# A gated delta-rule attention layer on eight cores: all short filters in 64-row tiles, beta moved into the inverse, the FFN bias in 128 rows, another load order and another instruction order

## The chip, the cores and the metric

The kernel runs on all 8 cores of one Trainium2 chip. Each core computes one of the 8 batch elements alone; nothing is exchanged. The metric is the device time of one execution in microseconds (us), that of the slowest core. A core has TensorE (PE) for matrix products, VectorE (DVE), ScalarE (ACT) and GpSimd (POOL) for the rest, and a queue (SP) that issues most transfers. Each engine works through its own list in order.

## The reference

Per batch element of 2048 tokens by 1024 channels, cut to what matters:

```python
mod = (silu(c) @ wmod).reshape(6, 1024)            # sa, ca, ga, sb, cb, gb
ga, gb = sign * maximum(abs, 0.25)                 # both bounded away from 0
h = layernorm(x) * (1 + ca) + sa
q, k, v = silu(conv4(h @ Wq)), silu(conv4(h @ Wk)), silu(conv4(h @ Wv))   # causal, 4 taps per channel, 4 heads of 256
beta = sigmoid(h @ Wb)
q, k = l2norm(q), l2norm(k)
# delta rule in chunks (the kernel takes 128 tokens for one)
A = (k * beta) @ k.T;  T = inv(eye + tril(A, -1));  u = T @ (v * beta);  w = T @ (k * beta)
u = u - w @ S;  o = q @ S + tril(q @ k.T) @ u;  S = S + k.T @ u
local = p0 * v + p1 * conv3(v) + p2 * conv31(v)    # p = softmax(gates)
o = g * o + (1 - g) * local
x = x + ga * (rmsnorm(o) @ Wo)
h = layernorm(x) * (1 + cb) + sb
x = x + gb * tanh(h @ W1 @ W2 @ W3 + bias)
```

## The kernel before

Each core goes through three stages, which overlap.

**The start.** The float32 weights come in 64 transfers of 512 KB, numbered 0 to 63 (`ld(j)` on SP), into seven small staging buffers and later four parts of `w1t_sb`; each is turned into bf16 by DVE or ACT (`cast(j)`), which frees the buffer for the transfer seven further on. Transfers 0 to 15 hold two of the three FFN weights. PE multiplies them (`w12(half, i)`, eight PSUM banks at once; half 0 takes transfers 3i to 3i+2 in step i, half 1 takes 12+i), DVE and ACT copy the eight banks (`ev12`), and PE multiplies by the third weight (`w3`, transfers 16 to 23). Between those products it makes the rows of the modulation (`rows`, transfers 24 to 39) and turns them into columns (`cols`). Then come the projections' weights, transfers 40 to 63. `firl` on SP loads the long filter once the last `w3` is done; `fir` on PE makes its spectra.

**The blocks.** Eight blocks of 256 tokens, two chunks of 128 each. For k, q and v: `proj` (4 steps of 4 matmuls for each of 4 banks), a copy into `z`, the four-tap filter as matmuls with diagonal matrices, `silu`. PE runs the filter in small tiles of its array. q uses 64 by 64 tiles, four at once, `conv64(k, b, P)`: 32 matmuls for one half of the channels, two banks. k uses 32 by 32 tiles, `conv16(k, b, M)`: 64 matmuls for one half, with all four banks held over both halves; v uses `conv8(k, b, R)`: 64 matmuls, eight tiles at once, two banks. The channels of the weights are permuted to suit the tile (`_tiled`).

Per chunk n: the Gram matrix `kkt`, the inverse in levels (`lv`, `n1`, `n2`, `m1`, `m2`, `fin` on PE, with a copy, a transpose and a spread on ACT and DVE between them), copied to `Tst` by `et`; v in time order (`vtr`, copied by `ev` into one of three buffers `vtm`); `vbss` on POOL, which multiplies v by beta and k's norm into the one buffer `vbs`; `ebs` on POOL, the difference of two chunks' v, for the part of the long filter that crosses chunks (`eb`, of which only rows 96 to 127 meet a coefficient that isn't 0); `spec`, `lg` for the long filter; and the recurrence `ks`, `y`, `su`, `qs`, `om`. `y` multiplies `Tst` by `vbs`. In the same time POOL loads and PE multiplies the other modulation vectors (`mld`, `mrow`), and the output weight and FFN weight are scaled.

**The output.** Per chunk: `wo` (16 matmuls of 512 columns), a second layer norm, `ff` (two halves of 8 matmuls with the FFN weight and one that adds the bias, the three rows of `brow3` times three rows of ones), tanh, the residual, the store. It starts when the last projection and filter are done (`over_blocks`), while the last chunks of the recurrence still run.

The order on each engine is written out call by call at the end of its section. A second table of bank numbers belongs to it: `ps.take` waits until the bank's last reader is done.

## Time and profile before

| | |
|---|---|
| time, 3 runs | 743.86 us median, 739.37 to 793.39 |
| profiled execution | 744.16 us, its span 742.6 us on core 6 (the others 723.3 to 736.9) |
| PE busy | 661.4 us (89%), 7595 matmuls and 7664 weight loads |
| DVE busy | 565.5 us (76%) |
| ACT busy | 417.6 us (56%) |
| POOL busy | 193.6 us (26%) |
| transfers | 105.45 MB |

PE's share counts matmuls whose ends are modelled and overlap, so 89% isn't its peak. The share is also a mean over the three stages: read the stage in which a change lies.

### The profile page before, as it was taken

The numbers are of one execution on the slowest core, as the hardware profiler recorded it, in microseconds if no ns is written. First come the engines' busy times: TensorE is split into PE (matmuls) and PEld (weight loads), VectorE is DVE, ScalarE is ACT, GpSimd is POOL, SyncE is SP. The second block draws the span as 40 slices with busy tenths as digits, with TensorE's granted clock in tenths as the row PEclk, the third lists the DMA queues.
The fourth block names the chain that finished last, engine by engine and source line by source line (L and its number), as shares of the span: only waits on it lengthen the run. The fifth ranks groups of instructions, "written<-read, shape, count | busy, mean of one in ns | idle before, by whom it ended". The sixth has DMA issues, their size and how long they took to land.

```text
span 742.6 us, 22378 instructions; the slowest of 8 cores (723.3 to 742.6 us)
## 1 busy us (share of the span) xinstructions
PE 661.4 (89%) x7595; PEld 442.8 (60%) x7664; DVE 565.5 (76%) x1554; ACT 417.6 (56%) x906; POOL 193.6 (26%) x167
## 2 busy tenths in 40 slices
PE   0668998997998799999989988999978999999896
PEld 0223454586776677778768866778854645446342
DVE  2874443476789759887987988799856999979885
ACT  0362232456688667886866677666655465525522
POOL 0000000033254543535412223423405220142210
PEclk9979998699999989999999999999988999999998
DMA  8999969757274543865752434261268656953564
GB/s 238 303 320 310 301 201 294 151 104 129 33 144 72 94 78 74 102 143 73 143 88 86 83 93 74 45 87 30 83 177 180 177 112 160 191 164 101 120 179 141
DMA packets 121508, 105.45 MB, mean 142 GB/s; under 512 B 68926, under 2 KB 102261, under 8 KB 121014
## 3 DMA queue, kind: packets, MB, share of 16 engines
q1 hardware_dynamic: 98150, 89.29, 47.1%
q0 software_dynamic: 20944, 10.53, 11.5%
q10 hardware_dynamic: 2304, 4.20, 1.6%
q8 instruction: 65, 1.06, 0.6%
q14 instruction: 45, 0.37, 0.2%
HBM read 79.38 MB, written 18.89 MB: 132 GB/s over the span
## 4 chain that ended last, share of the span: by engine, by line
PE 76%; DMA 10%; issue 5%; DVE 4%; SPq 2%; ACT 1%; DVEq 0%; ACTq 0%; POOLq 0%
PE ps L579 18%; PE ps L838 8%; PE ps L828 8%; PE ps L507 4%; PE ps L494 3%; DMA mst<-wmod 3%; PE ps L759 3%; DMA kst<-w 2%; PE ps L535 2%; PE ps L617 2%; PE ps L751 2%; DMA y<-firlT 2%; PE ps L735 2%; PE ps L777 2%; PE ps L808 2%
## 5 line engine op out<-in xcount | busy, mean ns | idle before, releaser
L579 PE MATMUL ps<-h,wv_sb 128*128 128x256 bf16 x512 | 77.3, 275 | 3.3 <-issue 2.9
L579 PE MATMUL ps<-h,wk_sb 128*128 128x256 bf16 x512 | 79.2, 281 | 0.7 <-issue 0.6
L579 PE MATMUL ps<-h,wq_sb 128*128 128x256 bf16 x512 | 78.0, 277 | 0.5 <-DVE y L1484 0.3
L2047 POOL TENSOR_SCALAR vbs<-vtm,gt 128x256 bf16<-128x256 bf16 x64 | 61.1, 968 | 66.2 <-PE ps L800 41.1
L838 PE MATMUL ps<-wq_sb,h 128*128 128x512 bf16 x250 | 61.5, 386 | 2.7 <-DMA h<-xn 2.4
L828 PE MATMUL ps<-wk_sb,ofm 128*128 128x512 bf16 x249 | 61.7, 390 | 1.9 <-DMA ofm<-o_d 1.3
L494 PE MATMUL ps<-w1t_sb,w_sb 128*128 128x512 bf16 x126 | 34.8, 441 | 28.8 <-DVE w1t_sb L1046 16.9
L579 PEld LDWEIGHTS ps<-h,wk_sb 128*128 128x128 bf16 x512 | 46.9, 100 | 18.3 <-issue 10.9
L579 PEld LDWEIGHTS ps<-h,wv_sb 128*128 128x128 bf16 x512 | 47.6, 98 | 13.4 <-issue 4.7
L579 PEld LDWEIGHTS ps<-h,wq_sb 128*128 128x128 bf16 x512 | 48.6, 99 | 9.0 <-issue 1.9
L1406 DVE TENSOR_TENSOR E<-NN,cb_sb 128x512 bf16<-128x512 bf16 x112 | 47.8, 434 | 2.1 <-PE ps L687 1.5
L1887 ACT ACTIVATE th<-ps 128x512 f32<-128x512 f32 x32 | 19.0, 594 | 52.7 <-PE ps L840 51.5
L2038 POOL TENSOR_TENSOR eb<-vtm 128x1024 bf16<-128x1024 bf16 x16 | 34.0, 2125 | 55.1 <-ACT vtm L1837 54.9
L2031 POOL TENSOR_TENSOR gt<-gt,cf_sb 128x8 f32<-128x8 f32 x16 | 27.3, 1708 | 66.9 <-DVE gt L1380 66.9
L494 PEld LDWEIGHTS ps<-w1t_sb,w_sb 128*128 128x128 bf16 x128 | 13.8, 110 | 49.3 <-issue 39.0
L838 PEld LDWEIGHTS ps<-wq_sb,h 128*128 128x128 bf16 x256 | 24.1, 99 | 31.3 <-issue 6.2
L828 PEld LDWEIGHTS ps<-wk_sb,ofm 128*128 128x128 bf16 x256 | 24.7, 100 | 29.2 <-issue 5.7
L1521 DVE TENSOR_TENSOR S<-S,ps 128x512 bf16<-128x512 bf16 x56 | 37.7, 678 | 2.8 <-PE ps L808 2.4
L2058 POOL TENSOR_TENSOR bst<-bst,cf_sb 128x1 f32<-128x1 f32 x16 | 10.6, 661 | 105.7 <-DVE bst L1563 105.7
L2025 POOL TENSOR_TENSOR lnst<-lnst,cf_sb 128x2 f32<-128x2 f32 x8 | 5.8, 730 | 114.4 <-DVE lnst L1289 114.4
L1863 ACT ACTIVATE osq<-ob 128x256 bf16<-128x256 f32 x64 | 26.7, 417 | 12.8 <-DVE ob L1530 10.8
L507 PE MATMUL ps<-w_sb,w12t 128*128 128x512 bf16 x124 | 29.9, 393 | 3.6 <-ACT w12t L1050 3.2
(245 smaller groups left out, 1756.8 us busy)
## 6 DMA issues: line engine op xcount, KB each, us to landing
xs<-x SPq DMA_DIRECT2D x16, 512.0 KB, 5.9
mst<-wmod POOLq DMA_DIRECT2D x16, 512.0 KB, 6.0
...
w1t_sb<-wv SPq DMA_DIRECT2D x8, 512.0 KB, 11.4
...
```

Of the source, the lines that this page charges most:

```text
L494: mm = e.matmul(ps.view("w12", half, j), w2_sb[:, 1024 * g + 128 * j:1024 * g + 128 * (j + 1)], w1t_sb[:, 1024 * g + 512 * half:1024 * g + ...
L507: mm = e.matmul(bk, w12t[:, 1024 * g + 128 * c:1024 * g + 128 * (c + 1)], w3_sb[:, 1024 * g + 512 * half:1024 * g + 512 * half + 512], sta ...
L579: mm = e.matmul(bk[:, 256 * i:256 * (i + 1)], wsb[k][:, 2048 * p + 256 * g + 128 * i:2048 * p + 256 * g + 128 * (i + 1)], hb[b % 2][:, 256 ...
L759: mm = e.matmul(bk, C(mat), half_of(y, half), start=(i == 0), stop=(i == 2))
L828: mm = e.matmul(bk, ofm[n % NOF][:, 128 * g:128 * (g + 1)], wk_sb[:, 1024 * g + 512 * half:1024 * g + 512 * half + 512], start=(g == 0), s ...
L838: e.matmul(bk, h2[n % 3][:, 128 * g:128 * (g + 1)], wq_sb[:, 1024 * g + 512 * half:1024 * g + 512 * half + 512], start=(g == 0), stop=False)
L1406: return e.tensor_tensor(inv_bufs[n % 2][2][:, 512 * j:512 * (j + 1)].rearrange("p (h b t) -> p h b t", h=4, b=4), src.unsqueeze(2).broadc ...
L1521: e.tensor_tensor(half_of(S, h), half_of(S, h), ps.view("su", n, h), ALU.add).then_inc(ps.free("su", n, h), 1)
L1863: e.activation(osq[:], head(ob, h), AF.Square, accum_out=ost[:, h:h + 1]).then_inc(s_nsq, 1)
L2031: e.tensor_tensor(gt[b % 2][:, o + 16:o + 24], gt[b % 2][:, o:o + 8], cf[:, 0:8], ALU.pow).then_inc(s_np, 1)
L2038: e.tensor_tensor(eb[:], vtm[(n - 1) % 3][:], vtm[n % 3][:], ALU.subtract).then_inc(s_eb, 1)
L2047: last = e.tensor_scalar(head(vbs, h), head(vtm[n % 3], h), gt[b % 2][:, 184 + 4 * c + h:185 + 4 * c + h], None, ALU.mult)
```

## The change

**The filters.** k and v use `conv64` as q does; `conv16` and `conv8` are gone. A call covers half of the channels, takes two banks and has 32 matmuls. Over the kernel, 2048 matmuls on 32 rows become 1024 on 64 rows, and as many weight loads. `silu` of k can start after the first half.

**Beta.** `vbss` is gone. `et`, which was a plain copy of the inverse, multiplies it by beta and k's norm (broadcast on DVE, four calls on ACT), and `y` takes `vtm` itself. `xe` takes another factor, made once per block by the new `nb3` on DVE. There are four `vtm` buffers, not three.

**The difference.** `ebs` moves from POOL to DVE and computes rows 96 to 127 alone; `eb` is zeroed once.

**The bias.** `brow3` has 128 rows, zeroed by POOL (`bzero`, which waits for `over_blocks`) but for the three that are loaded; the bias matmul takes all 128.

**The orders** of all five lists are new, among them that of the first transfers, which now go by number.

```diff
-CONV_TILE = {"k": 32, "q": 64, "v": 32}
+CONV_TILE = {"k": 64, "q": 64, "v": 64}
...
-        vtm = [sb("vtm%d" % i, 1024) for i in range(3)]
-        vbs = sb("vbs", 1024)
+        vtm = [sb("vtm%d" % i, 1024) for i in range(4)]
...
-            brow3 = B("brow3", 1024, BF16, 3)
+            brow3 = B("brow3", 1024)
...
             def y(n, p, bank):
-                pe.wait_ge(s_vb, n + 1)
+                pe.wait_ge(s_ev, 4 * n + 4)
...
-                terms = [vbs, Xb] if n else [vbs]
+                terms = [vtm[n % 4], Xb] if n else [vtm[n % 4]]
...
-                e.matmul(bk, cb[0:3, CB["ones3"]:CB["ones3"] + 128], brow3[:, 512 * half:512 * (half + 1)],
+                e.matmul(bk, C("ones3"), brow3[:, 512 * half:512 * (half + 1)],
                          start=False, stop=True).then_inc(s_f, 1)
...
-            w12(0, 0, 0, 1, 2, 3, 4, 5, 6, 7); w12(0, 1); w12(0, 2); w12(0, 3); w12(1, 0, 7, 4, 2, 3, 1, 5, 0, 6)
+            w12(0, 0, 0, 1, 2, 3, 4, 5, 6, 7); w12(0, 1); w12(0, 2); w12(0, 3); w12(1, 0, 0, 4, 3, 6, 7, 2, 1, 5)
...
+            def nb3(b):
+                g = gt[b % 2]
+                v.wait_ge(s_np, 2 * b + 1)
+                e.tensor_scalar(g[:, 192:200], g[:, 168:176], -1.0, None, ALU.mult).then_inc(s_nb, 1)
...
+            def et(n):
+                e.tensor_tensor(v4(Tst[n % 2][:]), v4(ps.view("fin", n)),
+                                gt[n // 2 % 2][:, 184 + 4 * (n % 2):188 + 4 * (n % 2)].unsqueeze(2).broadcast_to([128, 4, 128]),
+                                ALU.mult).then_inc(ps.free("fin", n), 1)
...
+            def ebs(n):
+                v.wait_ge(s_vz, 1)
+                v.wait_ge(s_ev, 4 * n + 4)
+                if n:
+                    v.wait_ge(s_xf_mm, 6 * n)
+                e.tensor_tensor(eb[96:128, :], vtm[(n - 1) % 4][96:128, :], vtm[n % 4][96:128, :], ALU.subtract).then_inc(s_eb, 1)
...
-                a.wait_ge(s_conv[k], {"k": 2 * b + 2, "q": 2 * b + p // 2 + 1, "v": 2 * b + p // 2 + 1}[k])
+                a.wait_ge(s_conv[k], 2 * b + p // 2 + 1)
...
+                for h in range(4):
+                    last = e.mul(hx(Tst[n % 2], h), hx(ps.view("fin", n), h), gt[n // 2 % 2][:, o + h:o + h + 1])
+                last.then_inc(ps.free("fin", n), 1)
...
+            def bzero():
+                over_blocks(g)
+                e.memset(brow3[:], 0.0).then_inc(s_vz, 1)
```

The first place is SP's list at the very start. `w2` and `w1t` are the first two FFN weights, `x` is the input of the layer norm, the small ones are constants. Before:

```order
L2082 DMA h1<-w2 128x1024
L2082 DMA h0<-w2 128x1024
L2082 DMA z_k<-w2 128x1024
L2082 DMA z_q<-w1t 128x2x512
L2082 DMA kst1<-w2 128x1024
L2082 DMA kst0<-w1t 128x2x512
L2082 DMA z_v<-w2 128x1024
L2093 DMA xs0<-x 128x1024
L2086 DMA cb_sb<-cb 128x1444
```

Now:

```order
L2060 DMA h0<-w2 128x1024
L2060 DMA h1<-w2 128x1024
L2060 DMA kst0<-w1t 128x2x512
L2060 DMA kst1<-w2 128x1024
L2060 DMA z_k<-w2 128x1024
L2060 DMA z_q<-w1t 128x2x512
L2060 DMA z_v<-w2 128x1024
L2060 DMA h0<-w2 128x1024
L2060 DMA h1<-w1t 128x2x512
L2064 DMA cb_sb<-cb 128x1444
```

The third transfer of the first product step (`kst0<-w1t`) went from place 6 to place 3, and the input `x` went from place 8 to behind transfer 22.

The second place is PE's list in block 0, around the first filters of k. L579 and L578 are `proj`, L599 is `conv16`, L635 and L597 `conv64`, L559 and L558 `fir`. Before:

```order
L579 MATMUL ps<-h,wk_sb 128x256 x4
L579 MATMUL ps<-h,wq_sb 128x256 x4
L599 MATMUL ps<-z_k,cdiag 32x256 x64
L579 MATMUL ps<-h,wq_sb 128x256 x4
L599 MATMUL ps<-z_k,cdiag 32x256 x64
L579 MATMUL ps<-h,wq_sb 128x256 x4
L579 MATMUL ps<-h,wv_sb 128x256 x4
```

Now:

```order
L578 MATMUL ps<-h,wk_sb 128x256 x4
L558 MATMUL ps<-y,yc 128x512
L578 MATMUL ps<-h,wq_sb 128x256 x4
L558 MATMUL ps<-y,yc 128x512
L597 MATMUL ps<-z_k,cdiag 64x256 x32
L578 MATMUL ps<-h,wq_sb 128x256 x12
L597 MATMUL ps<-z_q,cdiag 64x256 x32
```

The two halves of k's filter stood 4 matmuls apart and 128 matmuls long together; now each is 32 long, and this second half comes 17 rows behind the first.

The third place is the difference `eb` of chunk 0. Before, on POOL, between the beta product (L2047) and a load of a modulation vector (L2007):

```order
L2031 TENSOR_TENSOR gt<-gt,cf_sb 128x8
L2025 TENSOR_TENSOR lnst<-lnst,cf_sb 128x2
L2007 DMA mst<-wmod 128x8x256 x2
L2047 TENSOR_SCALAR vbs<-vtm,gt 128x256 x4
L2038 TENSOR_TENSOR eb<-vtm 128x1024
L2007 DMA mst<-wmod 128x8x256
```

Now, on DVE, between the transposes and spreads of the inverse (L1418, L1376) and the sums of squares (L1340, L1345):

```order
L1441 TENSOR_SCALAR m_3<-vtm,gt 128x256
L1340 TENSOR_TENSOR sqb<-kst 128x1024
L1418 STREAM_TRANSPOSE NN<-NN 128x128
L1345 TENSOR_SCALAR gt<-ps 128x4
L1457 TENSOR_TENSOR eb<-vtm 32x1024
L1376 TENSOR_TENSOR E<-NN,cb_sb 128x512
L1240 BN_STATS lnst<-xs 128x6
```

It left POOL and stands in DVE's list ahead of a spread of the inverse.

## Rows read from the trace of the kernel before

**Rows 1.** The page: GB/s in 40 slices, the code queue, the chain of waits
```profile
GB/s 238 303 320 310 301 201 294 151 104 129 33 144 72 94 78 74 102 143 73 143 88 86 83 93 74 45 87 30 83 177 180 177 112 160 191 164 101 120 179 141
...
q8 instruction: 65, 1.06, 0.6%
...
PE 76%; DMA 10%; issue 5%; DVE 4%; SPq 2%; ACT 1%; DVEq 0%; ACTq 0%; POOLq 0%
```

**Rows 2.** Two stretches: us, then busy us of PE, PEld, DVE, ACT, POOL; granted clock, DMA, GB/s
```profile
500.00:560.00 60.00, 53.78 (x883) 43.92 (x887) 47.59 (x133) 35.99 (x88) 16.59 (x14) 0.94 0.32 90
600.00:650.00 50.00, 49.68 (x309) 25.27 (x315) 46.72 (x107) 28.81 (x61) 6.21 (x8) 1.00 0.78 172
```

**Rows 3.** PE in order of time at the start: start, us, matmuls [idle before, what ended it]
```profile
46.74 16.86 PE L494 MATMUL ps<-w1t_sb,w_sb 128*128 128x512 bf16 x63 [5.71 <-ACT w12t L1050]
66.77 10.22 PE L507 MATMUL ps<-w_sb,w12t 128*128 128x512 bf16 x39 [3.17 <-ACT w12t L1050]
...
108.69 0.55 PE L646 MATMUL ps<-wbgl_sb,h 128*128 128x20 bf16 x16
...
123.05 1.09 PE L559 MATMUL ps<-y,yc 31*128 31x512 f32 x2 [3.46 <-DMA y<-firlT]
```

**Rows 4.** DVE's conversion of transfer 9, and one copy of a bank by ACT
```profile
34.89 0.69 DVE L1046 CAST w_sb<-kst 128x1024 bf16<-128x1024 f32 x1 [0.79 <-DMA kst<-w]
```
```profile
41.13 0.58 ACT L1050 CAST w12t<-ps 128x512 bf16<-128x512 f32 x1 [1.46 <-PE ps L494]
```

**Rows 5.** PE on core 6: matmuls that waited for nothing in the trace
```profile
261.04 0.18 PE L656 MATMUL ps<-cb_sb,sqb 128*128 128x1 bf16 x1 [3.63 <-issue]
...
387.97 0.72 PE L599 MATMUL ps<-z_k,cdiag 32*32 32x256 bf16 x50 [2.13 <-issue]
...
432.32 0.49 PE L579 MATMUL ps<-h,wv_sb 128*128 128x256 bf16 x3 [1.80 <-issue]
...
492.62 0.83 PE L579 MATMUL ps<-h,wv_sb 128*128 128x256 bf16 x6 [0.99 <-issue]
...
545.09 0.83 PE L599 MATMUL ps<-z_k,cdiag 32*32 32x256 bf16 x36 [4.47 <-issue]
```

**Rows 6.** The same on core 4
```profile
538.17 0.60 PE L599 MATMUL ps<-z_k,cdiag 32*32 32x256 bf16 x36 [3.10 <-issue]
```

**Rows 7.** PE, three filters and the matmuls behind them: 32-row k and v, 64-row q
```profile
384.21 0.84 PE L599 MATMUL ps<-z_k,cdiag 32*32 32x256 bf16 x64
384.98 0.61 PE L579 MATMUL ps<-h,wv_sb 128*128 128x256 bf16 x4
```
```profile
162.33 1.07 PE L635 MATMUL ps<-z_q,cdiag 64*64 64x256 bf16 x32
163.34 0.61 PE L579 MATMUL ps<-h,wk_sb 128*128 128x256 bf16 x4
...
164.75 1.07 PE L617 MATMUL ps<-z_v,cdiag 32*32 32x256 bf16 x64
165.75 0.61 PE L579 MATMUL ps<-h,wk_sb 128*128 128x256 bf16 x4
```

**Rows 8.** PE in the output stage: output product (L828), FFN product (L838), bias (L840)
```profile
719.33 1.90 PE L828 MATMUL ps<-wk_sb,ofm 128*128 128x512 bf16 x8
721.06 1.89 PE L838 MATMUL ps<-wq_sb,h 128*128 128x512 bf16 x8
722.88 0.39 PE L840 MATMUL ps<-brow,cb_sb 3*128 3x512 bf16 x1
723.20 1.90 PE L838 MATMUL ps<-wq_sb,h 128*128 128x512 bf16 x8
```

**Rows 9.** DVE and POOL at one moment of block 3
```profile
314.62 2.54 DVE L1406 TENSOR_TENSOR E<-NN,cb_sb 128x512 bf16<-128x512 bf16 x1
314.74 2.13 POOL L2038 TENSOR_TENSOR eb<-vtm 128x1024 bf16<-128x1024 bf16 x1
```

**Rows 10.** Groups by line: the squares on DVE
```profile
L1375 DVE TENSOR_TENSOR sqb<-kst 128x1024 bf16<-128x1024 bf16 x8 | 5.7, 711 | 0.8 <-PE ps L656 0.4 <-ACT kst L1804 0.2
```

More of the change, by code:

```diff
@@ L273, in build_nc @@
         Tst = [sb("Tst%d" % i, 512) for i in range(2)]
-        gt = [sb("gt%d" % i, 192, F32) for i in range(2)]
+        gt = [sb("gt%d" % i, 200, F32) for i in range(2)]
         S = sb("S", 2048)
@@ L1105, in em1, with et_waits @@
                 q.copy(inv_bufs[n % 2][1][:], ps.view("m1", n)).then_inc(ps.free("m1", n), 1)
-            def et(n):
+            def et_waits(n):
                 q.wait_ge(s_ip[n % 2], IP(n, 11))
+                q.wait_ge(s_nb, 3 * (n // 2) + 1)
                 if n >= 2:
                     q.wait_ge(s_y, 2 * (n - 1))
-                q.copy(Tst[n % 2][:], ps.view("fin", n)).then_inc(ps.free("fin", n), 1)
             def ye(n, p):
@@ L1311, in g0 @@
                         v.wait_ge(*ps.read("lg", n, 1))
+                        v.wait_ge(*ps.read("fin", n))
+                        for p in range(2 if n else 0):
+                            v.wait_ge(*ps.read("ks", n, p))
                     v.wait_ge(s_wq, b - 1)
-                    v.wait_ge(s_vb, 2 * b - 2)
                 e.tensor_tensor(gt[b % 2][:, 0:40], ps.view("gmm", b)[:, 0:40], small[:, 0:40], ALU.add).then_inc(
@@ L1511, in xe @@
                 for h in (2 * p, 2 * p + 1):
-                    last = e.tensor_scalar(head(Xb, h), inPs(ps.view("ks", n, p), h), nbt[:, 4 * n + h:4 * n + h + 1], None,
+                    last = e.tensor_scalar(head(Xb, h), inPs(ps.view("ks", n, p), h), gt[n // 2 % 2][:, 192 + 4 * (n % 2) + h:193 + 4 * (n % 2) + h], None,
                                            ALU.mult)
@@ L1853, in xe @@
                 for h in (2 * p, 2 * p + 1):
-                    last = e.mul(head(Xb, h), inPs(ps.view("ks", n, p), h), nbt[:, 4 * n + h:4 * n + h + 1])
+                    last = e.mul(head(Xb, h), inPs(ps.view("ks", n, p), h),
+                                 gt[n // 2 % 2][:, 192 + 4 * (n % 2) + h:193 + 4 * (n % 2) + h])
                 last.then_inc(ps.free("ks", n, p), 1)
@@ L2031, in npow @@
                 e.tensor_tensor(gt[b % 2][:, o + 16:o + 24], gt[b % 2][:, o:o + 8], cf[:, 0:8], ALU.pow).then_inc(s_np, 1)
-            def ebs(n):
-                g.wait_ge(s_vz, 1)
-                g.wait_ge(s_ev, 4 * n + 4)
-                if n:
-                    g.wait_ge(s_xf_mm, 6 * n)
-                e.tensor_tensor(eb[:], vtm[(n - 1) % 3][:], vtm[n % 3][:], ALU.subtract).then_inc(s_eb, 1)
-            def vbss(n):
-                b, c = divmod(n, 2)
-                g.wait_ge(s_ev, 4 * n + 4)
-                g.wait_ge(s_nb, 2 * b + 2)
-                if n:
-                    g.wait_ge(s_y, 2 * n)
-                for h in range(4):
-                    last = e.tensor_scalar(head(vbs, h), head(vtm[n % 3], h),
-                                           gt[b % 2][:, 184 + 4 * c + h:185 + 4 * c + h], None, ALU.mult)
-                last.then_inc(s_vb, 1)
             def npw(n):
```

951 lines of the change are left out of this document (462 added, 489 removed).

## The prediction

> **What bounds the kernel now.** I read the chain of waits by engine first: it is PE for 76% of the span, transfers for 10%, and 5% is "issue", time in which PE waited for nothing that the trace shows [rows 1]. So the kernel is bound by PE's list, and three things can shorten it: less work in the list, less waiting at the start, less "issue". Then I read PE in order of time. Up to 108.69 us it makes the FFN weight, with waits of 5.71 and 3.17 us for copies out of its banks and, further on, 3.46 us for the long filter's transfer [rows 3]. After that it is nearly without waits on other engines: DVE is the next fullest, 46.72 of 50 us between 600 and 650, but PE has 49.68 there [rows 2]. What remains are gaps in the middle of a group of matmuls [rows 5]. A profile of one execution is the basis: 742.6 us of span in an execution of 744.16 us, 0.3 us above the median of the three runs, so I subtract from 744.2.
>
> **The start.** Transfers land one after the other: at 301 to 320 GB/s a transfer of 512 KB (0.524 MB) takes about 1.7 us [rows 1] (slices 2 to 4). Before, the third transfer of the first product step came sixth; now it comes third. That alone buys nothing, since the copy of eight banks that ends PE's wait at 46.74 needs the whole first half. What counts is transfer 9: it landed just ahead of 34.89 us [rows 4]. Ahead of it then stood two blocks of `x` and transfers 10, 11 and 12, which now stand behind it: five times 1.7 is 8.7, so it lands at about 26. Transfers 10 and 11, needed in the same step, land at 29.6, against 34.8 for the last one before: 5.2 us earlier. ACT then converts 12 to 14, the last landing at 34.8 and done by 35.9, and copies five banks at 0.58 us [rows 4], 2.9 us. So the second half starts at 38.8 instead of 46.74 [rows 3]: **7.9 us earlier**, at least 5.2 (the step ahead), at most 9.5 (DVE and ACT free at once). From there to 108.69 PE has the same matmuls. It stays ahead only if the transfers keep pace. Transfer 31, the last for the first modulation row, lands at 29.6 plus 22 times 1.74 = 67.9, and PE wants it after seven `w3` steps of eight matmuls, 1.73 us each as in [rows 8], at 58.9 + 12.1 = 71. Transfer 39 lands at 81.8 and is wanted six such steps and two short turns into columns later, after 71 + 10.4 = 81.4 and the turns. The slack is 2 us and about 1, so I keep 7.9.
>
> At the long filter part of it is lost. Its transfer is issued after the last `w3` and landed 14.4 us after 108.69, and PE waited 3.46 us for it [rows 3]. Now PE has three groups of projections fewer ahead of it (18, not 21; a group is half the columns of eight matmuls of 512, so 1.73 / 4 = 0.43 us [rows 8]), so the wait grows by 1.3. Net **-6.6 us**.
>
> **The filters' own time.** A 64-row half takes from 162.33 to 163.34 = 1.01 us. The 32-row half of v takes 1.00 us from 164.75, that of k 0.77 us from 384.21 [rows 7]. So v's 16 halves cost nothing and k's 16 halves cost up to 16 x 0.24 = 3.8 us; the first of each pair is often some 0.1 slower, so I take **+3.4 us** (0 to 3.8). The Trainium skill, "TensorEngine Tiling (Array Packing)", section Overview, gives 16 independent tiles at 32x32 and 4 at 64x64; by it a 64-row half would take twice the time of a 32-row one. The rows disagree, and the measurement decides.
>
> **The gaps.** Five gaps of 3.63, 2.13, 1.80, 0.99 and 4.47 us, 13.0 us together, end in the middle of a group: after 7 of 8, 14 of 64, 1 of 4 matmuls [rows 5]. No operand can be missing there. On core 4 the last of them stands ahead of the same matmul, the 36th from the end of the group, with 3.10 us [rows 6]. A wait at the same instruction on different cores, in a kernel whose cores share nothing, is a wait for the program's code. The code queue brought 65 packets of 1.06 MB in all [rows 1], 16 KB each; PE's 15259 records make about 235 to a packet. A 32-row half is 128 records in 0.77 to 1.00 us, so two halves of k empty a packet in under 2 us, while a packet of projections lasts about 13 (0.108 us for two records, half of 0.216 [rows 8]). Each of these gaps lies in or a few us behind such a filter. After the change a half is 64 records in 1.01 us. I expect most to go, but not all, since other small matmuls also come fast and the transfers that share the queues stay: **-9 us** of 13 (0 to 13). The second effect is the clock: the granted clock is 0.94 between 500 and 560 us, where the 4.47 us gap lies [rows 2], which is 3.6 us of pulses withheld in 60 us, at the lower of its two levels (1.2 against 2.4 GHz) after the gap. Two such gaps are over 3.5 us; I take **-2 us** (0 to 4).
>
> **The bias.** Eight matmuls of the output product take 721.06 - 719.33 = 1.73 us, 0.216 each. In an FFN half eight take 1.82 and the bias one 0.32 [rows 8]: 2.14 us against 9 x 0.216 = 1.95. The matmul on 3 rows costs 0.1 us on either side of itself. With 128 rows it should be one like the others: 0.19 x 32 = 6.1 us of PE. PE has few waits in this stage, but DVE is at 93% [rows 2], so some may turn into waits for DVE. I take **-5 us** (2 to 6.1).
>
> **Beta and the difference.** POOL loses `vbss` and `ebs`. PE waited for neither. The beta product moves into `et`, which was one copy and is one on DVE 11 times and four short calls on ACT 5 times; it is on the way from `fin` to `y`, where PE has projections to do meanwhile: 0, and up to 1 us per chunk if they run out, that is in the last two chunks. `ebs` on DVE: the nearest row is the squares, 0.711 us for 1024 columns [rows 10], so 16 x 0.71 = 11.4 us of DVE time. Against it, POOL no longer holds DVE up: an operation of 0.42 us took 2.54, ending with POOL's `eb` of 2.13 [rows 9]. DVE's sum stays near 566. On PE's chain 0, with -3 to +10 as ends. `bzero` waits for the end of the blocks in POOL's list, with the norms of block 7's k and of chunk 11 queued behind it; they are wanted after that point anyway: 0. If the cover were gone, the inverses of chunks 14 and 15 would start late by POOL's wait.
>
> **The new order** has the same matmuls but for the above; the waits it removes and adds among DVE, ACT and the transfers can't be read from the old trace. 0, with -6 to +10 as ends.
>
> **Sum:** 744.2 - 6.6 + 3.4 - 9 - 2 - 5 = 725.
>
> **The rivals.**
> The code wait stays: the packet comes late because other transfers fill the queues, not because PE is quick. Then the 11 us stay: 736 us. For it: the gap at 432.32 stands in a projection, not in a filter [rows 5]. Against it: two of the five stand inside a 32-row filter. The Trainium skill, "Runtime: NRT & Kernel Launch", section Instruction fetch mechanics, says that code streams in blocks of 16 KiB and that crossing a boundary is mostly hidden; by that rule, too, the change would gain nothing here, and the 13 us of gaps in this trace speak against it.
>
> More than forecast. The gaps all go (-4), the clock stays up (-2), DVE is no longer held by POOL (-3) and the order is a little better (-4): 712.
>
> Nothing is carried through. The start's gain is lost in waits for the block's input turned by transfers, and the bias gain in DVE: 725 + 6.6 + 5, and 6 of the order's 10: 743.
>
> Slower: the difference at the head of DVE's list. DVE now stops at `ebs` until ACT has copied all four heads of v, and behind it stands the spread of the inverse, on which PE's next level waits. Each costs 0.71 plus the wait. With 1.2 us per chunk reaching PE, 16 chunks eat the 19 us; from 2.2 us on the kernel is slower by over 2%. At 2.2: 725 + 16 x 2.2 = 760. For it: DVE is 93% busy in places [rows 2]. Against: four buffers of v let ACT run ahead.
>
> Four tiles at half the rate of sixteen: a half of v would take 2.0 us and one of k 1.54, against the 1.00 and 1.01 forecast, 16 x 1.0 + 16 x 0.53 = 24 us more: 749. q's filter, of the same form, denies it [rows 7].
>
> **How the numbers follow.** 2% (about what a measurement of this kernel can tell) is 15 us: faster means under 729. Forecast 0.50 (717 to 733, of which a sixth is above 729), code wait stays 0.17, more than forecast 0.15, nothing carried 0.08, slower 0.10, tiles at half the rate under 0.01. Faster by over 2%: 0.42 + 0.15 = 0.57; slower by over 2%: 0.10; within 2%: 0.33. The range goes from the better case's 712 less its 4 us of uncertainty to just above 743; it leaves out the slower case and the tails.
>
> **What would show it.** The second half of the first product starts at about 39 us and the last `w3` ends at about 101; PE waits 4 to 6 us for the long filter, ending near 115. A filter half of k takes 1.0 us. Gaps with "issue" inside groups sum to under 5 us, and PE's granted clock is above 0.95 throughout the blocks. An FFN half takes 1.95 us. POOL's busy time falls by at least the 34 us of sixteen `eb`, and DVE's stays within 10 us. I am wrong if such gaps still sum to over 10 us, if PE's waits on DVE between 150 and 560 us sum to over 15, or if PE idles in the last 100 us for DVE.

## The result, and the profile after

The changed kernel takes 716.05 us (median of 4 runs, 712.44 to 720.25), the kernel before 743.06 us: a ratio of 0.9645 with an interval of 0.9578 to 0.9713. That is 27 us less, where 19 were forecast. In a later series of its own the changed kernel took 714.62 us, 0.9638 (0.9583 to 0.9692). The profiled execution took 714.64 us, with a span of 712.7 us on core 6. In some executions the cores of one half of the chip run at a lower clock, or the time is over 1.5% above the fastest of its kernel; ratios, their intervals and means of spans leave these out, medians and ranges do not.

The page of the changed kernel, the lines that answer to [rows 1]: GB/s in 40 slices, the code queue, and the chain of waits by engine.
```profile
GB/s 238 311 315 313 224 279 261 140 208 129 53 152 83 83 138 66 110 129 51 79 137 66 62 97 100 75 82 71 149 135 204 152 101 218 121 132 199 166 160 121
...
q8 instruction: 57, 0.93, 0.5%
...
PE 76%; DMA 16%; SPq 3%; DVE 2%; issue 2%; ACT 1%; POOLq 0%; DVEq 0%; ACTq 0%
```
"Issue" fell from 5% to 2% of a shorter chain, and transfers rose from 10% to 16%: what PE still waits for is data, hardly ever code. Two stretches, the columns as in [rows 2]:
```profile
500.00:560.00 60.00, 52.63 (x632) 37.06 (x631) 49.28 (x147) 37.18 (x92) 6.87 (x6) 0.93 0.66 176
600.00:650.00 50.00, 50.00 (x346) 28.34 (x345) 47.57 (x102) 28.28 (x66) 3.38 (x5) 1.00 0.57 155
```
PE in order of time at the start, which answers to [rows 3]:
```profile
40.05 15.46 PE L493 MATMUL ps<-w1t_sb,w_sb 128*128 128x512 bf16 x64 [3.10 <-DVE w12t L1012]
58.99 1.24 PE L506 MATMUL ps<-w_sb,w12t 128*128 128x512 bf16 x5 [3.48 <-ACT w12t L1012]
...
101.29 0.55 PE L608 MATMUL ps<-wbgl_sb,h 128*128 128x20 bf16 x16
...
114.88 2.04 PE L558 MATMUL ps<-y,yc 31*128 31x512 f32 x2 [3.23 <-DMA y<-firlT]
```
The second half of the first product starts 6.7 us earlier on this core and 9.0 us earlier in the median of the cores (37.7 after 46.7), the long filter 8.2 us earlier on this core and in the median (112.4 after 120.6). ACT's conversion of transfer 9 (before on DVE, [rows 4]), and its copies of banks:
```profile
25.10 1.03 ACT L1008 CAST w_sb<-kst 128x1024 bf16<-128x1024 f32 x1
...
37.05 2.54 ACT L1012 CAST w12t<-ps 128x512 bf16<-128x512 f32 x5 [2.48 <-PE ps L493]
```
A half of k's filter with the matmuls behind it ([rows 7]), and two FFN halves ([rows 8]), each in order of time on PE:
```profile
151.03 1.07 PE L597 MATMUL ps<-z_k,cdiag 64*64 64x256 bf16 x32
152.04 0.61 PE L578 MATMUL ps<-h,wq_sb 128*128 128x256 bf16 x4
```
```profile
693.35 1.89 PE L800 MATMUL ps<-wq_sb,h 128*128 128x512 bf16 x8
695.08 0.38 PE L802 MATMUL ps<-brow,cb_sb 128*128 128x512 bf16 x1
695.29 1.89 PE L800 MATMUL ps<-wq_sb,h 128*128 128x512 bf16 x8
```
A half of k takes 1.01 us, an FFN half 695.29 - 693.35 = 1.94 us. PE's waits on core 6 by what ended them (us in total, times, longest), without those of the start:
```profile
PE ps L790 <- DMA ofm<-o_d: 4.8, 2, 4.2
...
PE ps L534 <- DMA mst<-wmod: 3.9, 4, 2.5
...
PE ps L618 <- DVE sqb L1340: 3.0, 2, 2.7
...
PE ps L713 <- DVE eb L1457: 1.3, 1, 1.3
```
No line of it says "issue": on this core none of the gaps of [rows 5] is left. Over the eight cores I added up the gaps with "issue" of 0.15 us or more behind 120 us: 13.2 us in the mean before, 1.0 after. The same tables give the means by what PE waited for: start 31.3, then 23.7; DVE 9.1, then 7.8; ACT 0.8, then 3.5; o turned round 1.1, then 2.3; the pieces of the modulation weight 3.3, then 2.5. The mean granted clock of the cores went from 0.9625 to 0.9656, the mean of their spans from 732.9 to 707.1 us.

### The profile page after: what moved, and what is told of

It reads as the page before. It is cut to its first block, busy times and chain, and to the rows that moved or that the text cites. A ratio compares the mean times of both kernels' runs of the same rounds, so it can differ in the third digit from the quotient of the medians.

```text
span 712.7 us, 20317 instructions; the slowest of 8 cores (701.2 to 712.7 us)
## 1 busy us (share of the span) xinstructions
PE 657.3 (92%) x6640; PEld 448.4 (63%) x6640; DVE 565.5 (79%) x1583; ACT 411.4 (58%) x922; POOL 99.6 (14%) x89
## 4 chain that ended last, share of the span: by engine, by line
PE 76%; DMA 16%; SPq 3%; DVE 2%; issue 2%; ACT 1%; POOLq 0%; DVEq 0%; ACTq 0%
PE ps L578 19%; PE ps L800 7%; PE ps L790 7%; DMA mst<-wmod 6%; PE ps L597 5%; PE ps L506 4%; PE ps L493 3%; PE ps L713 2%; PE ps L721 2%; PE ps L534 2%; DMA ofm<-o_d 2%; PE ps L697 2%; DMA z_k<-w1t 2%; PE ps L749 2%; PE ps L762 2%
## 5 line engine op out<-in xcount | busy, mean ns | idle before, releaser
L578 PE MATMUL ps<-h,wq_sb 128*128 128x256 bf16 x512 | 78.1, 279 | 0.7 <-DVE wq_sb L1008 0.7
L578 PE MATMUL ps<-h,wk_sb 128*128 128x256 bf16 x512 | 77.3, 277 | 0.7 <-DVE h L1263 0.7
L578 PE MATMUL ps<-h,wv_sb 128*128 128x256 bf16 x512 | 77.8, 276 | 0.1
L790 PE MATMUL ps<-wk_sb,ofm 128*128 128x512 bf16 x256 | 64.0, 397 | 4.8 <-DMA ofm<-o_d 4.8
L578 PEld LDWEIGHTS ps<-h,wk_sb 128*128 128x128 bf16 x512 | 47.5, 99 | 17.0 <-issue 9.0
L578 PEld LDWEIGHTS ps<-h,wq_sb 128*128 128x128 bf16 x512 | 47.9, 100 | 12.3 <-issue 5.0
L493 PE MATMUL ps<-w1t_sb,w_sb 128*128 128x512 bf16 x128 | 34.3, 434 | 21.2 <-DVE w1t_sb L1008 13.7
L578 PEld LDWEIGHTS ps<-h,wv_sb 128*128 128x128 bf16 x512 | 47.7, 99 | 8.6 <-issue 1.4
L1376 DVE TENSOR_TENSOR E<-NN,cb_sb 128x512 bf16<-128x512 bf16 x112 | 45.4, 415 | 1.1 <-issue 0.2
L493 PEld LDWEIGHTS ps<-w1t_sb,w_sb 128*128 128x128 bf16 x128 | 13.6, 109 | 41.4 <-issue 30.9
L1053 ACT CAST NN<-ps 128x256 bf16<-128x256 f32 (+1 forms) x60 | 19.7, 328 | 22.8 <-PE ps L640 20.1
L1449 DVE SCALAR_TENSOR_TENSOR m<-ps,gt,m 128x256 f32<-128x256 f32 x64 | 30.2, 474 | 3.2 <-ACT m L1833 2.9
L1829 ACT CAST vtm<-ps 128x256 bf16<-128x256 f32 x64 | 23.8, 372 | 15.3 <-PE ps L701 15.0
L697 PE MATMUL ps<-sdiag,vfm 128*128 128x256 bf16 x128 | 32.3, 278 | 0.0
```

The lines of the kernel that those rows point to most:

```text
L493: mm = e.matmul(ps.view("w12", half, j), w2_sb[:, 1024 * g + 128 * j:1024 * g + 128 * (j + 1)], w1t_sb[:, 1024 * g + 512 * half:1024 * g + ...
L578: mm = e.matmul(bk[:, 256 * i:256 * (i + 1)], wsb[k][:, 2048 * p + 256 * g + 128 * i:2048 * p + 256 * g + 128 * (i + 1)], hb[b % 2][:, 256 ...
L697: e.matmul(bk[:, 256 * i:hi_], vv[b % 2][:, m, 4 + 128 * c:132 + 128 * c], sdiag[:, 512 * m:512 * m + 256], start=True, stop=False, skip_g ...
L790: mm = e.matmul(bk, ofm[n % NOF][:, 128 * g:128 * (g + 1)], wk_sb[:, 1024 * g + 512 * half:1024 * g + 512 * half + 512], start=(g == 0), s ...
L1376: return e.tensor_tensor(inv_bufs[n % 2][2][:, 512 * j:512 * (j + 1)].rearrange("p (h b t) -> p h b t", h=4, b=4), src.unsqueeze(2).broadc ...
L1449: e.scalar_tensor_tensor(m, ps.view("vtr", n, h).rearrange("p (i r t) -> p i r t", i=2, r=2)[:, :, 1, :], mixes(n)[:, h, 1:2], m, ALU.mult ...
```

## Experiments

Times are medians; "of before" is the ratio to the kernel before, timed beside it. The last column is the difference to the kernel that was edited (for before, from the ratio; for the changed kernel, from the two ratios, its own being 0.9645, or 0.9638 in the last series). For the runs that start from the changed kernel the two intervals together leave 5 to 6 us either way, so +3.3 and -3.6 are not clear of noise by this column alone. A finer reading is the mean of the eight cores' spans, which is given where it matters: 704.8 us (last series) and 706.5 for the changed kernel, 731 to 732 for the kernel before.

| run | us | of before (interval) | against the edited kernel |
|---|---|---|---|
| bias alone, in before | 737.29 | 0.9939 (0.9908 to 0.9971) | -4.5 |
| wide filters alone, in before | 729.05 | 0.9800 (0.9757 to 0.9843) | -14.9 |
| both, in before | 723.23 | 0.9703 (0.9652 to 0.9755) | -22 |
| filters in 32-row pieces, in after | 728.93 | 0.9799 (0.9754 to 0.9843) | +11.4 |
| old load order, in after | 720.03 | 0.9690 (0.9647 to 0.9734) | +3.3 |
| bias on 3 rows, in after | 723.50 | 0.9736 (0.9687 to 0.9786) | +6.8 |
| difference on POOL, in after | 740.29 | 0.9965 (0.9930 to 0.9999) | +24 |
| POOL work for nothing, in after | 724.93 | 0.9769 (0.9714 to 0.9823) | +10 |
| the same, waiting, in after | 743.08 | 0.9991 (0.9952 to 1.0030) | +26 |
| banks one by one, in after | 713.34 | 0.9597 (0.9549 to 0.9645) | -3.6 |
| three waits shortened | 707.77 | 0.9537 (0.9478 to 0.9597) | -7.5 |
| the changed kernel again | 714.62 | 0.9638 (0.9583 to 0.9692) | 0 |

### One part alone: the bias

```
-brow3 = B("brow3", 1024, BF16, 3)
+brow3 = B("brow3", 1024)                      # zeroed by POOL, rows 0 to 2 loaded
-e.matmul(bk, cb[0:3, ones3], brow3[:, half], ...)
+e.matmul(bk, C("ones3"), brow3[:, half], ...)
```


> The kernel before with one part of the change alone: the bias matmul of each FFN half on 128 rows (rows 3 to 127 of its operand zero) in place of 3. Theory (the 3-row matmul costs 0.1 us on either side of itself): an FFN half falls from 2.14 to 1.95 us, all 32 together 6.1 us, and the kernel gets 5 us faster (2 to 6.1). Rival (DVE sets the pace of the last stage): the halves get shorter, PE's waits for DVE and for the turned input grow by as much, and the time changes by less than 2 us.

Measured: 4.5 us faster (2.2 to 6.8). The bias matmul and the FFN half behind it on PE:
```profile
716.64 0.38 PE L840 MATMUL ps<-brow,cb_sb 128*128 128x512 bf16 x1
716.86 1.89 PE L838 MATMUL ps<-wq_sb,h 128*128 128x512 bf16 x8
```
0.22 us from the bias to its successor, against 0.32 in [rows 8], and the eight matmuls ahead of it took 1.72 us here, against 1.82 there: the size of the mechanism is as read, 0.2 us per half, and most of it reaches the end. The rival (DVE sets the pace) falls.

### One part alone: the wide filters

Both filters of the kernel before, conv16 and conv8, got the 64-row loop of conv64 in the same places, on the same banks and with the same waits:
```
-for j in range(4): for r in range(4): for c in range(4):   # conv16: 64 matmuls 32x32 per column half
+for i in range(2): for j in range(4):                      # 32 matmuls 64x64 per pair of banks
+    for r in range(2): for c in range(2):
```


> The kernel before with its order kept and only the short filters of k and v turned into 64 matmuls of 64 rows per half, in place of 128 of 32 rows. Theory (the gaps are waits for PE's code, made by 128 fast records per half): the gaps with "issue" fall from 13 us to under 4, the granted clock between 500 and 560 us rises from 0.94 to above 0.96, the filters' own time grows by 3.4 us (k's halves 0.77 to 1.0), and the kernel gets 8 us faster (5 to 12). Rival (the packet comes late because other transfers fill the queues, and what removed the gaps was the new order): the gaps still sum to over 10 us and the time changes by 0 to +4 us.

Measured: 14.9 us faster (11.7 to 18.1), more than the theory's 8. The gaps with "issue" fell from 13.2 to 1.4 us in the mean of the cores. k's last two halves, of which one held the gap of 4.47 us in [rows 5], on PE:
```profile
530.92 1.07 PE L592 MATMUL ps<-z_k,cdiag 64*64 64x256 bf16 x32
531.92 0.62 PE L660 MATMUL ps<-kst 128*128 128x128 bf16 x8
532.47 1.07 PE L592 MATMUL ps<-z_k,cdiag 64*64 64x256 bf16 x32
533.48 0.28 PE L730 MATMUL ps<-sdiag,vfm 128*128 128x256 bf16 x1
```
A half has 32 matmuls here and had 64; the expectation's 64 and 128 count each with its weight load. No gap is left in the two halves. The old order stood unchanged, so the rival (the new order removed the gaps) falls. The filters' own time, summed from the starts of each half and of the group behind it and averaged over the cores, went from 13.7 to 16.8 us for k and from 16.9 to 16.1 for v (the gaps left out): 2.3 us more. Beyond the forecast are 2.8 us of gaps and the clock: its mean over the cores went from 0.9625 to 0.9735 and between 150 and 550 us from 0.979 to 0.992. Of a mean core span of 733 us 3.75% was withheld before, 27.5 us, and 2.65% of 718 us in this run, 19.0 us; over the executions timed side by side it is 26.0 and 19.0. Not all of it can be laid to the gaps. Between 150 and 550 us the traces of the eight cores show 27 stretches at the lower level before, and gaps with "issue" are most of PE's waiting in the microseconds ahead of 12 of them; in this run there are 14 such stretches.

### The reverse: the same filters in 32-row pieces

```
-mm = e.matmul(bks[r][64*c:64*c+64, ...], cdiag[64*r:64*r+64, ...], zv[k][64*r:64*r+64, ...])
+t = 64 if k == "q" else 32
+for s in range(0, 64, t):                                 # ahead of the loop over c
+    x0, y0 = 64 * r + s, 64 * c + s
+    mm = e.matmul(bks[r][y0:y0+t, ...], cdiag[x0:x0+t, ...], zv[k][x0:x0+t, ...])
```


> The changed kernel with every 64-row filter matmul of k and v written as two 32-row ones on the same banks, columns and order, so 128 records of each kind per half in place of 64, and nothing else. Theory (record rate makes the gaps): a half keeps its 1.0 us or nearly, q8 gets some 16 packets more, gaps with "issue" inside groups come back with 8 to 13 us, and the kernel gets 8 to 14 us slower. Rival (the new order or the freed queues removed the gaps): no gaps, time within 2 us. Second rival (32-row tiles, eight at once, are themselves slower): a half takes 1.5 to 2 us and the 32 halves add 16 to 32 us with no gaps.

Measured: 11.4 us slower by the ratios, 12.9 by the medians. The gaps are back, 9.8 us in the mean of the cores (7.3 to 11.8). Core 6, PE, and the code queue of the page:
```profile
205.53 0.94 PE L600 MATMUL ps<-z_k,cdiag 32*32 32x256 bf16 x50 [3.30 <-issue]
353.68 1.69 PE L600 MATMUL ps<-z_k,cdiag 32*32 32x256 bf16 x56 [2.94 <-issue]
414.33 0.51 PE L600 MATMUL ps<-z_v,cdiag 32*32 32x256 bf16 x20 [1.33 <-issue]
466.35 0.83 PE L600 MATMUL ps<-z_v,cdiag 32*32 32x256 bf16 x41 [0.69 <-issue]
478.05 0.30 PE L600 MATMUL ps<-z_k,cdiag 32*32 32x256 bf16 x8 [1.86 <-issue]
```
```profile
q8 instruction: 65, 1.06, 0.6%
```
All five stand inside a filter; core 4 has the one of the first row ahead of the same matmul (x50), with 1.93 us. A half took 1.13 us for k and 1.04 for v without its gaps, so the second rival (32-row tiles are slow) falls too. Nothing was changed here but the number of matmuls, and with it their size, so the gaps are shown to come from it. That they are waits for code is argued from their places (the same matmul on different cores) and from the packets, not seen as such. One expectation missed, by a count of mine: a half went from 32 to 64 matmuls, with as many weight loads, so to 128 records of both kinds together and not of each. The trace has 1024 matmuls and 1024 weight loads more, and q8 brought 8 packets more, not 16. A packet of 16 KB therefore holds 256 of the trace's records, near the 235 that I had worked out, and two 32-row halves are just one packet, gone in 2 us.

The clock did not answer as it did in the kernel before. Over all executions used it went from 0.967 to 0.965, some 2 us of withheld pulses, and between 150 and 550 us it is 0.983 here, against 0.981 and 0.985 in the two traces of the changed kernel.

The Trainium skill, "Runtime: NRT & Kernel Launch", section Instruction fetch mechanics, says that crossing a block of 16 KiB is mostly hidden. It nearly is in the runs with wide filters, where the gaps sum to 1.0 and 1.4 us in the mean of the cores; here 8 blocks more cost 8.8 us of gaps, so the measurement decides.

### The loads in their old order

```
-ld(6); ld(7); ld(8); consts(); ld(9); ld(10); ld(11); ld(12); ... ld(22); xld(0); ... ld(26); xld(1)
+ld(6); xld(0); consts(); ld(7); ld(8); ld(10); ld(11); xld(1); ld(12); ld(9); ld(13); ...
```


> The changed kernel with the two early blocks of x and the transfers 10 to 12 put ahead of transfer 9 again in SP's list, as before the change, and nothing else moved. Theory (the landing of transfer 9 sets the start of the second half of the first product): it lands five transfers of 1.7 us later, the second half starts at 46 to 48 us in place of 40.05, the long filter starts at 120 to 122 in place of 114.88, and the kernel gets 6.6 us slower (5 to 8). Rival (the start's lead is lost at later waits): the second half starts late but the blocks' end moves by under 2 us.

Measured: 3.3 us slower by the ratios (4.0 by the medians). On core 6, PE:
```profile
37.74 5.91 PE L493 MATMUL ps<-w1t_sb,w_sb 128*128 128x512 bf16 x16 [6.82 <-ACT w1t_sb L1008]
46.74 13.43 PE L493 MATMUL ps<-w1t_sb,w_sb 128*128 128x512 bf16 x48 [3.10 <-DVE w12t L1012]
```
The landing of transfer 9 sets this start: the second half is back at 46.4 in the median of the cores (37.7 in the changed kernel), the long filter at 119.5 (112.4, and 110.3 in the changed kernel's later run). So the mechanism is shown. Its value at the end is less certain: of the 7 to 9 us at the long filter 3.3 to 4.0 reach the slowest core's time, with 5 to 6 us of noise either way, and in the mean of the cores' spans it is 5.0 to 6.7 us (711.5 after 706.5 and 704.8). The forecast's 6.6 is not refuted by this.

### Bias and filters together, in the kernel before

```
-CONV_TILE = {"k": 32, "q": 64, "v": 32}      # and the loops of the second run
+CONV_TILE = {"k": 64, "q": 64, "v": 64}
-brow3 = B("brow3", 1024, BF16, 3)            # and the rest of the first run
+brow3 = B("brow3", 1024)
```


> The kernel before, its order and its early loads kept, with the wide filters of k and v and the bias on 128 rows, nothing else. One part alone gave 14.9 us (filters) and 4.5 us (bias). Theory (each part is worth the same whatever the rest): 723.5 us (719 to 728), so that the new loads (4.0 us when they were undone alone), the new order and the beta product have some 7 us left between them, and order and beta together 3 or less. Rival (the parts free the same waits): 728 us or more, and the new order then carries what is missing.

Measured: 723.23 us, 0.9703. The parts add up: 4.5 + 14.9 = 19.4, against 20.6 by the medians and 22 by the ratio. From here to the changed kernel are 0.9703 - 0.9645 = 0.0058, 4.3 us, and the loads alone are worth 3.3. For the new order, beta in the inverse and the difference on DVE together 1 us remains, with an interval of some 5 us on either side. The run with the old load order differs from this one in these three parts alone: 0.9690 and 0.9703, again 1 us, and 711.5 and 713.3 us in the mean of the cores' spans. The forecast of 0 for the sum of them holds within that.

### The bias on 3 rows, in the changed kernel

```
-e.matmul(bk, C("ones3"), brow3[:, half], ...)
+e.matmul(bk, cb[0:3, ones3], brow3[:, half], ...)      # bzero() and the wait for it gone
```


> The changed kernel with the bias matmul on 3 rows again and the zeroing of its operand and the wait for it gone. Theory (0.19 us per half, PE has hardly a wait left in the last stage): an FFN half takes 2.14 us in place of 1.94 and the kernel gets 5 to 6 us slower. Rival (DVE or the turned input sets the pace there): under 2 us slower.

Measured: 6.8 us slower. PE, with 0.32 us from the bias matmul to its successor again:
```profile
703.02 0.38 PE L802 MATMUL ps<-brow,cb_sb 3*128 3x512 bf16 x1
703.34 1.90 PE L800 MATMUL ps<-wq_sb,h 128*128 128x512 bf16 x8
```
Between 4.5 in the one kernel and 6.8 in the other lies the 6.1 of the rows.

### The difference of v back on POOL

```
 # DVE's list: every ebs(n) taken out; POOL's list: ebs(0) ... ebs(15) put in
-v.wait_ge(...); e.tensor_tensor(eb[96:128, :], vtm[(n-1) % 4][96:128, :], vtm[n % 4][96:128, :], subtract)
+g.wait_ge(...); e.tensor_tensor(eb[:], vtm[(n-1) % 4][:], vtm[n % 4][:], subtract)
```


> The changed kernel with the 16 differences of v taken off DVE and given back to POOL, over 128 rows as before the change, at the places in POOL's list where its neighbours on DVE are waited for. Theory of the prediction (the place of the difference is worth nothing on PE's chain): POOL's busy time rises by some 34 us, DVE operations that meet it are held up to 2 us, PE does not wait for them, and the time changes by less than 3 us. Rival (taking POOL off the shared port was part of the gain beyond forecast): PE's waits for DVE grow and the kernel gets 4 to 8 us slower. Other rival (the difference on DVE costs, at the head of its list): 3 to 6 us faster.

Measured: 24 us slower, three times the worst that any theory gave. POOL and then PE on core 7:
```profile
336.54 2.12 POOL L2054 TENSOR_TENSOR eb<-vtm 128x1024 bf16<-128x1024 bf16 x1 [8.75 <-ACT vtm L1846]
338.62 0.95 POOL L2023 DMA_DIRECT2D mst<-wmod  x1
```
```profile
345.25 1.87 PE L534 MATMUL ps<-mst,cfm 128*1 128x256 bf16 x8 [6.62 <-DMA mst<-wmod]
```
POOL stood 8.75 us at the difference until ACT had copied v, and behind it stood the issue of a piece of the modulation weight, for which PE then waited 6.62 us. In the mean of the cores PE's waits for these pieces rose from 2.5 to 12.8 us, those for DVE from 7.8 to 11.4, and there are 1.9 for POOL itself. The clock fell too, from 0.967 to 0.958 over the executions used, which is 7 us of pulses more. Two causes are mixed in this: POOL's list, and POOL's work beside DVE's. The next two runs part them.

### POOL work for nothing, without and with the wait

```
+def pad(n):                                   # in POOL's list where ebs(n) stood in the run before
+    g.wait_ge(s_ev, 4 * n + 4)                # this wait and the next only in the second run
+    if n: g.wait_ge(s_xf_mm, 6 * n)
+    for i in range(2):                        # each after its predecessor
+        e.tensor_tensor(dump[:], cb[:, 512*i:512*i+512], cb[:, 512*i+256:512*i+768], subtract)
```


> The changed kernel, its differences of v left on DVE, with work for nothing on POOL: 16 times two subtractions of 128x512 constants (some 34 us in all), at the places that the difference had in the run with it on POOL, waiting for nothing of the chunk and waited for by nobody. The run with the difference on POOL was 20 to 24 us slower than the changed kernel. Theory P (POOL's work on 1024 columns holds DVE up, as the operation of 0.42 us that took 2.54): DVE's busy time rises by 5 us or more and the kernel gets 4 to 12 us slower. Theory Q (what cost the time there was POOL's list: the difference waits for the copies of v, and behind it stand the powers and the issues of the mst transfers): under 3 us slower.

> The same work for nothing on POOL at the same places, but now each waits for the four copies of v and the spectra of the chunk before, as the difference would; still nobody waits for its result. Theory Q (the wait in POOL's list is the cost): PE's waits for the mst transfers rise from 3.9 to over 10 us, waits for gates and norms grow, and the kernel is 12 to 22 us slower than the changed one, most of what the run with the difference on POOL lost. Theory P (DVE held up): like the run without the waits, within 3 us of it. Theory R (PE and ACT waiting for the late result were the cost): under 4 us slower, here and there.

Measured: 10 us slower without the wait, 26 us (28 by the medians) with it. Nobody reads the result in either, so theory R falls. Without the wait the durations of DVE's operations add up to 14.6 us more than in the changed kernel timed beside it (mean of the cores), PE's waits for DVE rise from 7.8 to 13.3 us, and those for the modulation pieces stay at 2.2. With the wait DVE's durations are 15.0 us more, PE's waits for DVE are 13.3 again, and those for the pieces are 15.5. So some 10 us are DVE held up and some 16 to 18 are POOL's list, each with the clock that such waits cost (0.966 and 0.957, after 0.967 over all executions of the changed kernel). Core 1 of the waiting run, POOL and PE:
```profile
342.68 2.71 POOL L2042 TENSOR_TENSOR dump<-cb_sb 128x512 bf16<-128x512 bf16 x2 [8.80 <-ACT vtm L1830]
345.33 0.95 POOL L2007 DMA_DIRECT2D mst<-wmod  x1
```
```profile
351.64 1.87 PE L535 MATMUL ps<-mst,cfm 128*1 128x256 bf16 x8 [6.93 <-DMA mst<-wmod]
```
And what is held up. Groups by line on DVE (busy us, mean ns), the waiting run and then the changed kernel again:
```profile
L1377 DVE TENSOR_TENSOR E<-NN,cb_sb 128x512 bf16<-128x512 bf16 x112 | 50.3, 458 | 1.1 <-PE ps L650 0.2
...
L1505 DVE TENSOR_TENSOR S<-S,ps 128x512 bf16<-128x512 bf16 x56 | 37.3, 676 | 1.0 <-PE ps L771 1.0
```
```profile
L1376 DVE TENSOR_TENSOR E<-NN,cb_sb 128x512 bf16<-128x512 bf16 x112 | 45.2, 413 | 1.1 <-PE ps L649 0.2
...
L1504 DVE TENSOR_TENSOR S<-S,ps 128x512 bf16<-128x512 bf16 x56 | 37.3, 677 | 1.8 <-PE ps L770 1.6
```
The operation with both inputs in SBUF grows by 45 ns in the mean of 112; the one that takes an input from PSUM stays. All groups that grew by 0.8 us or more in either run have their inputs in SBUF alone. The Trainium skill, "SBUF — State Buffer", section Terms, has it that DVE and GpSimd share a pair of ports as an exclusive lock, held for a whole instruction; the trace agrees, as in [rows 9], where 0.42 us became 2.54.

### The start's two waits taken away

```
-for j in range(8): ps.take(pe, ("w12", half, j), banks[j])       # all eight banks first
+if g == 0: ps.take(pe, ("w12", half, j), banks[j])               # each ahead of its first matmul
+if i == 3: gj = [(g, j) for j in W_LAST[half] for g in (6, 7)]   # last step bank by bank, each signalled
-for hf in range(2):                                              # w3 waits for both halves' copies
+for hf in range(1 + c // 4):
```


> The changed kernel with the start's two waits for copies taken away: in the last step of each half of the first product every bank gets its last two matmuls together, its copy starts at once and not after the whole half, the second half takes each bank as it comes free, and the first four w3 steps wait for the first half's copies only. Theory A (the waits of 3.10 us at 40.05 and 3.48 us at 58.99 are on the path to the end): the long filter starts 4 to 6 us earlier and the kernel gets 3 to 6 us faster than the changed one. Theory B (the transfers, one after the other at about 1.7 us each, set the end of this stage, as the slack of 1 to 2 us in the prediction says): the waits come back ahead of the modulation rows and of the projections' weights at 95 to 110 us, and the kernel gets under 2 us faster.

Measured: 713.34 us, 3.6 us less by the ratios and 2.7 by the medians. The long filter starts at 109.0 in the median of the cores, 1.3 us ahead of the changed kernel's later run and 3.4 ahead of its first. In the mean of the cores the waits for the first product and the third weight fell by 4.5 us (23.7 to 19.2), and 2.7 us came back further on, as theory B had it: 2.1 ahead of the modulation rows (L523) and 0.6 ahead of the projections (L583), each until DVE had converted a transfer. PE's waits on core 0:
```profile
PE ps L523 <- DVE wq_sb L1013: 1.6, 1, 1.6
...
PE ps L583 <- DVE wq_sb L1013: 1.0, 1, 1.0
```
The changed kernel has no wait of the first kind. Behind the long filter PE's waits for DVE are 8.3 us, after 7.8. The size lies between the theories, and it is not clear of noise in the slowest core's time; the mean of the cores' spans fell from 704.8 to 701.8 us.

### Three waits shortened

```
-proj("k",0,2,3); fir(0,0,3); proj("k",0,3,0,6); fir(0,1,4); proj("k",0,3,1); fir(1,0,5); ... fir(2,1,0)
+proj("k",0,2,3); proj("k",0,3,0,6); ... proj("q",0,1,3); fir(0,0,3); fir(0,1,4); ... fir(2,1,0)
-ofl(2); xfl(2); xfl(4); ofl(4)
+ofl(2); ofl(4); xfl(2); xfl(4)
```


> The changed kernel with three waits shortened: the banks of the first product freed one by one, as in the run before (713.3 us); the six projections around the long filter's matmuls put ahead of them, so that they cover some 2 to 3 us of the wait of 3.2 to 4.3 us for its transfer; and the fifth transfer of o turned round issued ahead of two blocks of x in SP's list (it was waited for 1.4 to 5.3 us). Theory (each of these waits lies on PE's chain): the wait ahead of the long filter falls below 1.5 us, and the kernel takes 709 to 712 us. Rival (every lead is met by a transfer further on, as after the first product): 713 us or more.

> The changed kernel itself, unedited, timed beside the other three on the same chip, so that their differences have a base of their own. Every theory expects 716 us (713 to 719), 0.9645 of the kernel before.

Measured: 707.77 us, 0.9537, beside 714.62 for the changed kernel: 7 us less, the fastest of all. The long filter's matmuls, the changed kernel again on core 6 and then this run on core 1, PE:
```profile
110.12 1.09 PE L558 MATMUL ps<-y,yc 31*128 31x512 f32 x2 [2.74 <-DMA y<-firlT]
111.14 0.91 PE L578 MATMUL ps<-h,wk_sb 128*128 128x256 bf16 x4
...
123.85 2.07 PE L558 MATMUL ps<-y,yc 31*128 31x512 f32 x2
```
```profile
108.01 7.05 PE L563 MATMUL ps<-y,yc 31*128 31x512 f32 x12
114.99 1.92 PE L602 MATMUL ps<-z_k,cdiag 64*64 64x256 bf16 x32
```
Stretches of the same two, the columns as in [rows 2]:
```profile
115.00:120.00 5.00, 5.00 (x10) 1.46 (x10) 1.47 (x3) 0.59 (x1) 0.00 (x0) 0.50 0.19 32
120.00:125.00 5.00, 5.00 (x12) 1.77 (x12) 0.00 (x0) 1.76 (x3) 0.00 (x0) 0.50 1.05 286
```
```profile
115.00:120.00 5.00, 5.00 (x77) 3.52 (x77) 3.07 (x6) 2.36 (x5) 0.00 (x0) 0.66 1.25 147
120.00:125.00 5.00, 3.36 (x42) 2.57 (x40) 3.22 (x13) 3.11 (x6) 1.64 (x1) 1.00 1.15 268
```
The wait itself fell from 3.5 to 0.6 us in the mean of the cores. More stands behind it: after a wait of 2.74 us the changed kernel runs five of its six pairs of filter matmuls at a granted clock of 0.50, the lower level of 1.2 GHz, until past 125 us, a pair taking 2.07 us where the first took 1.09. Without the wait, and with the pairs in a row, the clock still falls, but to 0.66 in a stretch, and is back at 1.00 from 120 to 125 us (0.66 once more to 130). Which of the two, the wait gone or the pairs put together, keeps it up was not tried apart. Between 100 and 150 us the mean clock of the cores is 0.79 in the changed kernel and 0.90 here; in the kernel before, where the pairs also stand in turn with projections behind a wait, it is 0.84. Of PE's waits for DVE 3.0 us stand ahead of the rows and the projections, as in the run before, and 9.3 behind the long filter, after 7.8.

## Why the prediction came out so

The forecast of 725 us lay 9 us above the result, inside the range of 708 to 745.

**The start.** "The second half of the first product starts at about 39 us" and "the last w3 ends at about 101" hold: 37.7 in the median and 101.29 on core 6. "The wait grows by 1.3" does so in part: 3.0 us became 3.7 in the mean of the cores, while on core 6 it is 3.23 after 3.46 us. There the transfer now lands 13.6 us behind the end of the last `w3` and not 14.4, and PE stood 0.67 us for the conversion of a projection's weight on the way. The term of -6.6 was worth 8.2 at the long filter; undoing the loads cost 3.3 to 4.0 in the time and 5.0 to 6.7 in the mean of the spans, so later waits, which I had counted only in the rival where nothing is carried, take back between 1.5 and 5 us.

**The filters' own time.** k's 16 halves take 17.2 in place of 13.7 us in the mean of the cores and v's 16.1 in place of 16.9: +2.7 where +3.4 stood. A 64-row half is no slower than q's, so the rival of half the rate is excluded.

**The gaps and the clock.** This is the step that was mis-sized. Its sum with the filters was 3.4 - 9 - 2 = -7.6; alone in the kernel before it measured -14.9. The gaps gave 11.8 us, not 9. The clock gave 7.0 to 8.5 us of withheld pulses in that run, not 2. I had priced the two gaps over 3.5 us on one core. That was right for the reverse run, where 9.8 us of gaps cost some 2 us of clock; what made the clock of the kernel before answer so much more is not shown. That the gaps come from the number of small matmuls was shown in both directions, and the rival "code wait stays" is out. Gaps, clock and filters make 11.8 + 7.0 - 2.3 = 16.5, an estimate, as a withheld pulse costs nothing while PE waits anyway; it lies in the interval of 11.7 to 18.1. One sign missed: the clock was to stay above 0.95 throughout the blocks, and on core 6 it is 0.93 between 500 and 560 us. In the changed kernel as a whole most of the clock's gain is not kept: 0.981 between 150 and 550 us, 0.985 in its later trace, against 0.979 before and 0.992 in that run. There PE waits less often but for longer at a time (between 150 and 550 us 10.2 gaps over 0.3 us per core, of 1.55 us in the mean, against 13.8 of 1.14 us in that run), as here on core 6 (the wait, and the stretch behind it):
```profile
257.97 0.35 PE L618 MATMUL ps<-cb_sb,sqb 128*128 128x1 bf16 x8 [2.70 <-DVE sqb L1340]
```
```profile
257.00:264.00 7.00, 6.03 (x53) 4.77 (x54) 4.75 (x14) 4.04 (x11) 5.30 (x2) 0.76 0.37 146
```

**The bias.** The term of -5 stands against -4.5 and 6.8 in the two directions, with 0.20 us per half in the trace.

**Beta, difference, order.** The sum of 0 holds within the error. Its reason, "POOL loses vbss and ebs. PE waited for neither", looked only at who waits for the result. In the changed kernel the difference on POOL, at the places that the run gave it, costs 24 us, through the issues behind it in POOL's list and through DVE, held up beside it. The places matter: in the kernel before POOL stood 54.9 us for the copies of v ahead of its 16 differences, and PE waited only 3.3 us for the pieces of the modulation weight. Other places in the changed kernel's list were not tried, so 24 us is the price of these and not of POOL. DVE's busy time on core 6 is 565.5 in both kernels although it got the difference; one row of its groups shows what that costs:
```profile
L1457 DVE TENSOR_TENSOR eb<-vtm 32x1024 bf16<-32x1024 bf16 x16 | 11.0, 688 | 0.6
```
The slower rival (1.2 to 2.2 us per chunk at the head of DVE's list) did not come: on core 6 PE waited once for it, 1.3 us. Whether the old order with nothing on POOL would be better or worse than the new one was not tried, so the shares of order and of POOL within their sum stay open.

**The sum.** -14.9 (filters, gaps, clock), -4.5 to -6.8 (bias), -3.3 to -4.0 (loads) and about -1 for the rest give 24 to 27 us of the 27. The one term that was mis-sized, by 7.3 us, makes most of the 9 us between forecast and result. The outcome lies nearest to the rival "more than forecast", of which gaps and clock held and "DVE is no longer held by POOL" can't be told apart from the order.
